# A decoder layer on one core: the first shared quarter moved between the last attention products, shared weights in four loads, reordered tail work

### What is the reference?

```python
x = x + attn(layernorm(x), W_Q, b_Q, W_K, b_K, W_V, b_V, W_O, b_O)       # 16 heads of 128, rotary, causal
x = x + mixer(layernorm(x), k, skip, ctx, ctx)                           # long convolution, 8 ranks x 16 filters
# feed-forward, on layernorm(x) as 2048 rows of 256:
combine = one_hot(top_k(softmax(x @ gate_w.T), 4)) weighted              # 16 experts, 4 per token
shared = silu_mul(x @ shared_gate_up.T, 704) @ shared_down.T             # 2 x 704 rows of weights
shared = shared * sigmoid(x @ shared_gate_vec.T)
sparse = sum over e of silu_mul(x @ w_gu[e].T, 176) @ w_d[e].T * combine[:, e]
x = x + shared + sparse
```

### What was edited?

Four things change. (1) The first shared quarter is now that of group 0 instead of group 2. Its turned tokens come from `again`, and its first gate and up products and its second gate product stand inside the drain's second step, with the turning of group 2's tokens after them. (2) `gus`, the shared gate and up weights, is loaded by four DMAs with a semaphore each, its columns in order of the units, and each part is split by ScalarE and VectorE inside the drain's first two steps. (3) All later shared units move by one or two places, the waits between up and down products change with them. (4) In the steps' mixer work the multiplies and sums are reordered, the destinations of the routing are made in a function of their own, and in the tail two additions of the slots' sums are moved behind others.

```diff
-TURNS = ((0, True), (1, True), (2, True), (0, False), (3, True), (1, False))
+TURNS = ((0, True), (1, True), (0, False), (2, True), (3, True), (1, False))
-SHARED_OF = (2, 0, 1, 3)
+SHARED_OF = (0, 2, 1, 3)
 # sync
             sp.wait_ge(v_ready, 2 * PAIRS * GROUPS)
-            sp.dma_start(gus_raw[:], gus_in).then_inc(gus_loaded, 16)
+            for q in range(PARTS):
+                sp.dma_start(gus_raw[:, :, gus_part(q)], gus_in[:, :, gus_part(q)]).then_inc(gus_loaded[q], 16)
 # TensorE, step(g, p)
+                if p == 1 and g == GROUPS:
+                    pe.wait_ge(back_added, 2 * (GROUPS - 1))
+                    token_turn(2)
                 if live(3):
 ...
                     transpose_probs(s, 0, live, order)
+                if p == 1 and g == GROUPS:
+                    shared_gate(0, 0)
 ...
                     weigh_values(s, p, 0, first)
                     between_weighings(g, p, live)
+                    if p == 1 and g == GROUPS:
+                        shared_rise(0, 0)
 ...
                 if p == 1 and g == GROUPS:
-                    pe.wait_ge(back_added, 2 * (GROUPS - 1))
-                    token_turn(2)
+                    pe.wait_ge(tl_done, CH * 3)
+                    token_turn(3)
+                    shared_gate(0, 1)
             attention(step)
 # TensorE, behind the drain
+            shared_rise(0, 1)
             token_logits(2, banks[0])
-            unit(0, 0)
-            unit(0, 1)
+            shared_gate(0, 2)
             pe.wait_ge(logit_taken, 3)
             cross_turn_v(last)
+            shared_rise(0, 2)
+            shared_down(0, 0)
             for j in range(2):
                 pe.wait_ge(vt_taken, 2 * last + j + 1)
                 cross_skip(last, j, banks[j])
+            shared_down(0, 1)
             pe.wait_ge(skip_taken, 2 * GROUPS)
             conv(0, 3)
-            unit(0, 2)
+            unit(0, 3)
             conv(3, 5)
 ...
 # ScalarE, step(g, p)
-                        if i == 2 and p == 1 and g == GROUPS:
-                            root((g - 2) * GB, (g - 1) * GB)
+                        if i == 1 and g == GROUPS and p < 2:
+                            if p == 1:
+                                root((g - 2) * GB, (g - 1) * GB)
+                            gus_high(2 * p)
+                            if p == 0:
+                                gus_high(1)
+                        if i == 3 and g == GROUPS and p == 1:
+                            gus_high(3)
+                            shared_silu(0, 0)
 ...
+                if g == GROUPS and p == 0:
+                    tokens_high(2)
+                if g == GROUPS and p == 1:
+                    tokens_high(3)
+                    shared_silu(0, 1)
 # VectorE, beside and beside_scored
+                if g == GROUPS and p == 0:
+                    tokens_again(0)
+                    gus_low(0)
                 if g == GROUPS and p == 1:
-                    token_moments(2 * GB, 3 * GB)
                     tokens_normal(2)
-                    tokens_low(2)
-                    for q in range(PARTS):
-                        ...
+                    gus_low(2)
+                    gus_low(3)
+                    shared_mult(0, 0)
+                    tokens_low(3)
 ...
+                if p == 0 and g == GROUPS:
+                    dve.wait_ge(back_added, 2 * (GROUPS - 1))
+                    token_moments(2 * GB, 3 * GB)
+                    gus_low(1)
+                    tokens_low(2)
 ...
                     cross_mult(h, f + 1, banks[1])
+                    cross_sum(h, f)
+                    cross_mult(h, f + 2, pt_bank)
                     cross_sum(h, f + 1)
-                    cross_mult(h, f + 2, pt_bank)
                     cross_mult(h, f + 3, banks[1])
+                    if p == 4 and h > 0:
+                        route_dest(h - 1)
 # VectorE, the tail
-                for nth, j in {1: ((0, 3), (0, 0)), 2: ((0, 1), (0, 2)), 3: ((1, 3), (1, 0), (1, 1)),
-                               4: ((1, 2), (2, 3), (2, 0)), 5: ((2, 1),)}.get(i, ()):
+                for nth, j in {1: ((0, 3), (0, 0)), 2: ((0, 1), (0, 2), (1, 3)), 3: ((1, 0), (1, 1), (1, 2)),
+                               4: ((2, 3),), 5: ((2, 0),)}.get(i, ()):
                     combine(nth, j)
             dve.wait_ge(comb_done, comb_at(SUMS - 1, GROUPS - 1))
             shared_add(GROUPS - 1)
+            combine(SUMS - 1, 1)
             combine(SUMS - 1, 2)
```

More of the change, by code:

```diff
@@ L51, with gus_part, gus_parts @@
 SUM_ORDER = (3, 0, 1, 2)
-TURNS = ((0, True), (1, True), (2, True), (0, False), (3, True), (1, False))
+TURNS = ((0, True), (1, True), (0, False), (2, True), (3, True), (1, False))
 TURN_AT = (2, 2, 0, 1, 0, 1)
-TURN_OF = {True: (0, 1, 2, 4), False: (3, 5)}
-SHARED_OF = (2, 0, 1, 3)
+TURN_OF = {True: (0, 1, 3, 4), False: (2, 5)}
+SHARED_OF = (0, 2, 1, 3)
 SHARED_AT = (0, 1, 1, 0)
+def gus_part(q):
+    return slice(q * SBLK * 128 // PARTS, (q + 1) * SBLK * 128 // PARTS)
+def gus_parts(i):
+    return -(-min(2 * i + 2, SBLK) * PARTS // SBLK)
 EARLY = EXPERTS // 2
@@ L311, in decoder @@
         consts_loaded = sem("consts_loaded")
-        gus_loaded = sem("gus_loaded")
+        gus_loaded = [sem(f"gus_loaded{q}") for q in range(PARTS)]
         gue_loaded = sem("gue_loaded")
@@ L329, in decoder @@
         logit_taken = sem("logit_taken")
-        warmed = sem("warmed")
         top_done = sem("top_done")
         run_zero = sem("run_zero")
-        run_done = sem("run_done")
         hits_ready = sem("hits_ready")
@@ L336, in decoder @@
         rank_taken = sem("rank_taken")
-        dest_made = sem("dest_made")
         dest_ready = sem("dest_ready")
@@ L341, in decoder @@
         weight_step = sem("weight_step")
-        weight_ready = sem("weight_ready")
-        table_step = sem("table_step")
         slot_ready = sem("slot_ready")
@@ L520, in _ @@
                     sp.dma_start(ys[j][:, i], rows.rearrange("(b p) d -> p b d", b=GB)).then_inc(ys_loaded[i][j], 16)
-            for j in (0, 1, 3, 2):
+            for j in (0, 3, 1, 2):
                 if j < GROUPS - 1:
@@ L726, in beside_free, with shared_block, shared_gate, shared_rise @@
                     pe.wait_ge(y_taken, FILTERS * h + 4 * (p - 4) + (1, 4, 3)[i])
+            def shared_block(blk, o, q):
+                f = slice(blk * 128, (blk + 1) * 128)
+                return product3_at(o[:], [(gus_hi[:, c, f], gus_lo[:, c, f], th[q][:, c, :], tl[q][:, c, :])
+                                       for c in range(CH)])
+            def shared_gate(k, i):
+                n, q = k * SCH + i, SHARED_AT[k]
+                if k == 0:
+                    pe.wait_ge(gus_lo_done, gus_parts(i))
+                if n == 0:
+                    pe.wait_ge(s_taken, 2 * PAIRS * GROUPS)
+                if i == 0:
+                    pe.wait_ge(tl_done, CH * ((2, 3, 5, 4)[k] + 1))
+                if n > 1:
+                    pe.wait_ge(sg_done, n - 1)
+                    if i == 1:
+                        pe.wait_ge(hm_done, n - 1)
+                if k == GROUPS - 1 and i < 2:
+                    pe.wait_ge(eh_done, SLOTS - 1 + i)
+                shared_block(2 * i, banks[2 + shared_bank(k, i)], q).then_inc(gate_ready, 1)
+            def shared_rise(k, i):
+                n, q = k * SCH + i, SHARED_AT[k]
+                if n == 0:
+                    pe.wait_ge(pt_taken, 2 * PAIRS * GROUPS)
+                if n == 1:
+                    pe.wait_ge(zt_taken, 2 * PAIRS * GROUPS)
+                if k == GROUPS - 1 and i < 2:
+                    pe.wait_ge(eht_taken, SLOTS - 1 + i)
+                    pe.wait_ge(rest_lo_done, SLOTS - 1 + i)
+                elif n > 1:
+                    pe.wait_ge(hm_done, n - 1)
+                shared_block(2 * i + 1, banks[4 + shared_bank(k, i)], q).then_inc(upb_ready, 1)
+            def shared_up(k, i):
+                shared_gate(k, i)
+                if i < SCH - 1:
+                    shared_rise(k, i)
             def step(g, p, live, first):
@@ L967, in _ @@
             token_ranks(2, banks[1])
+            unit(0, 4)
             pe.wait_ge(rank_taken, 3)
[L969 to L972, removed]
+            conv(5, 9)
+            unit(0, 5)
             conv(9, 12)
[L974 to L977, removed]
+            unit(1, 0)
             conv(12, FILTERS)
-            unit(1, 0)
+            unit(1, 1)
             pe.wait_ge(y_taken, FILTERS * GROUPS)
             cross_back(last)
-            unit(1, 1)
-            shared_up(1, 2)
+            unit(1, 2)
+            shared_up(1, 3)
             pe.wait_ge(back_added, 2 * GROUPS)
             token_turn(4)
-            shared_down(1, 1)
+            shared_down(1, 2)
             token_logits(last, banks[0])
-            unit(1, 3)
+            unit(1, 4)
             token_ranks(last, banks[1])
-            unit(1, 4)
             unit(1, 5)
@@ L1026, in _ @@
                 if s == SLOTS:
```

(81 more changed lines are left out.)

### What does the profiler show before the change?

One profiled execution on the slowest core, in us unless ns is written; L12 is line 12 of the kernel. 1 busy time (PEld: TensorE's weight loads), 2 busy tenths in 40 slices (PEclk: granted clock), 3 DMA queues, 4 the chain that ended last, 5 costly groups with the idle time before them and its releaser, 6 DMA issues.

```text
span 959.3 us, 19521 instructions
## 1 busy us (share of the span) xinstructions
PE 918.1 (96%) x6337; PEld 826.4 (86%) x6337; DVE 779.6 (81%) x1700; ACT 436.9 (46%) x1225; POOL 500.0 (52%) x384
## 2 busy tenths in 40 slices
PE   6899999999999999999999999887999999999996
PEld 6789888989899888999888899776887799999985
DVE  6978877977887989887798978667677988888867
ACT  3656645454334653333564334442245544444430
POOL 1453424465453425777353677514725177777760
PEclk9999999999999999999999999989999999999999
DMA  7786389899157952303893231414152277777869
GB/s 269 255 341 235 133 304 392 312 403 357 44 181 255 399 189 97 111 24 122 297 356 116 88 111 57 135 73 205 57 210 75 59 124 132 128 132 128 131 116 311
DMA packets 74641, 179.09 MB, mean 187 GB/s; under 512 B 7728, under 2 KB 41392, under 8 KB 73392
## 3 DMA queue, kind: packets, MB, share of 16 engines
q1 hardware_dynamic: 60096, 158.80, 45.8%
q0 software_dynamic: 14448, 19.05, 12.2%
HBM read 98.35 MB, written 79.47 MB: 185 GB/s over the span
## 4 chain that ended last, share of the span: by engine, by line
PE 80%; DVE 13%; issue 3%; DMA 2%; ACT 2%; SPq 0%; DVEq 0%; POOLq 0%; ACTq 0%
PE bank L542 11%; PE bank L544 11%; PE bank L543 10%; PE bank L797 6%; PE bank L622 5%; PE bank L930 4%; PE bank L608 3%; PE bank L777 3%; PE bank L781 3%; PE bank L779 3%; PE bank L645 3%; PE bank L647 2%; PE bank L646 2%; PE bank L888 2%; PE bank L898 2%
## 5 line engine op out<-in xcount | busy, mean ns | idle before, releaser
L1281 POOL TENSOR_TENSOR z_lo<-prob_t,z_hi 128x512 fp32r<-128x512 f32 x64 | 82.0, 1289 | 194.5 <-ACT z_hi L1153 170.0
L1487 DVE SCALAR_TENSOR_TENSOR turn<-bank,bqk,trig 128x1024 f32<-128x1024 f32 x128 | 161.3, 1278 | 23.3 <-PE bank L544 20.8
L1376 POOL DMA_INDIRECT sums<-ysb,token_at x79 | 123.0, 1557 | 61.9 <-DMA sums<-ysb,token_at 30.1
L1313 POOL TENSOR_TENSOR rot<-turn 128x512 f32<-128x512 f32 x64 | 98.2, 1535 | 105.5 <-DVE turn L1487 89.2
L1139 ACT COPY prob_t<-bank 128x512 f32<-128x512 f32 x64 | 37.5, 586 | 154.4 <-PE bank L608 154.4
L542 PE MATMUL bank<-xt_hi,w_hi 128*128 128x512 f32 x256 | 105.3, 411 | 2.4 <-DVE xt_lo L1451 1.7
L1105 ACT ACTIVATE prob<-prob,negmax 128x128 f32<-128x128 f32 x256 | 99.1, 388 | 2.5 <-DVE negmax L1472 2.4
L544 PE MATMUL bank<-xt_hi,w_lo 128*128 128x512 f32 x256 | 100.1, 391 | 0.0
L543 PE MATMUL bank<-xt_lo,w_hi 128*128 128x512 f32 x256 | 99.6, 389 | 0.0
L1116 ACT COPY v<-bank 128x512 f32<-128x512 f32 x64 | 37.6, 588 | 124.0 <-PE bank L544 122.8
L1343 POOL TENSOR_TENSOR kv<-c_t,v_t 128x512 f32<-128x512 f32 x64 | 75.9, 1213 | 24.4 <-ACT v_t L1073 16.8
(11 more groups left out here) (199 smaller groups left out, 2660.7 us busy)
## 6 DMA issues: line engine op xcount, KB each, us to landing
xs<-zeros SPq DMA_DIRECT2D x16, 2120.0 KB, 15.7
w_hi<-w_dram SPq DMA_DIRECT2D x24, 768.0 KB, 5.3
w_lo<-w_dram SPq DMA_DIRECT2D x24, 768.0 KB, 6.8
xe_all<-xs SPq DMA_DIRECT2D x79, 132.5 KB, 2.5
wo_hi<-wo_dram SPq DMA_DIRECT2D x26, 256.0 KB, 7.1
wo_lo<-wo_dram SPq DMA_DIRECT2D x26, 256.0 KB, 8.1
sums<-zeros SPq DMA_DIRECT2D x3, 2176.0 KB, 13.0
raw<-in_wqkv SPq DMA_DIRECT2D x16, 384.0 KB, 4.4
```

Source lines behind the costliest of these rows:

```text
L1281: nc.gpsimd.tensor_tensor(z_lo[h][:], prob_t[h][:], z_hi[h][:].bitcast(F32), ALU.subtract).then_inc(z_lo_done, 1)
L1313: nc.gpsimd.tensor_tensor(rot[m][1][:], turn[m][1], turn[m][2], ALU.add).then_inc(rot_pool, 1)
L1376: nc.gpsimd.indirect_dma_start(sums_dram[s % SUMS], bass.IndirectOffsetOnAxis(ap=token_at[:, s:s + 1], axis=0), ysb[s % YBUFS][:], None, c ...
L1487: last = nc.vector.scalar_tensor_tensor(turn_all[m][:, 2 * i:2 * i + 2, :], qk_bank[2 * m + i][:].unsqueeze(1).to_broadcast([128, 2, GT]), ...
```

### What were the times without the change?

| what | value |
|---|---|
| time, median of 3 runs | 962.55 us |
| the profiled execution's own time | 961.18 us |
| its span in the profile | 959.3 us |
| TensorE matmul (PE) busy | 918.1 us, 96% |
| TensorE weight load (PEld) busy | 826.4 us, 86% |
| VectorE (DVE) busy | 779.6 us, 81% |
| ScalarE (ACT) busy | 436.9 us, 46% |
| GpSimd (POOL) busy | 500.0 us, 52% |

### What did the forecast say?

TensorE bounds the kernel and no product is removed, so only its idle or slow time can be won. Terms: -5 - 2.5 + 1, some -7 us, giving 955.5 us, range 950 to 960.5.

### Faster or slower?

New time over old: 0.9954, so close to no change.

The changed kernel takes 957.02 us (median of five runs, 956.44 to 958.47), the kernel before 962.31 us beside it. The medians lie 5.3 us apart; the ratio of the executions' times is put at 0.9954, with a 95% interval of 0.9933 to 0.9976, which is 4.4 us, 2.3 to 6.4 us by the interval. The forecast was 955.5 us in a range of 950 to 960.5.

A forecast was written before the change was run, and what follows sets the result against it.

The forecast's parts named there:

- The hole in the drain: From 620 to 640 us, TensorE idle 7.4 us: moving shared blocks and turnings there saves about 5 us.
- the charge: In the drain, weight splits and a normalisation on ScalarE and VectorE sit inside the softmax chain: costs 1 us.
- the rival in which all land together and cost 3 us: Weight quarters land together at the end; ScalarE stalls before a probability copy, some 3 us; slower by over 0.2%: chance 0.07.
- The clock: In the drain, with the gap closed, the clock stays higher, worth 2 to 3 us of the slow matmuls.
- Behind the drain: From 650 to 670 us, 3.9 us idle stays about as large, as other fillers replace those taken away.
- The forecast's path to a slower time: Weight quarters land together, some 3 us; convolutions wait 6 us more on VectorE: near 965 us; slower by over 0.2%: 0.07.
- The reordered sums: In the full-attention steps, reordered sums and destinations bring nothing, as TensorE is busy all 10.00 of 10.00 us.
- The tail: At the kernel's end, set by the loads of the sums: its moved additions are worth nothing either way.

The follow-up runs named there:

- a run of the old order: Kernel before, order untouched, semaphores declared as in the changed kernel (five unused dropped, three added): 961.5 us, ratio 0.9998.

### Why was the prediction right, and which of its terms were not?

**Main cause.** The changed kernel is 5.3 us faster by the medians (957.02 against 962.31 us; the ratio of the executions is 0.9954, 0.9933 to 0.9976) because three shared products and a turning of tokens now run while TensorE used to stand idle between the last attention products, and because TensorE runs at the upper clock for more of the time. With these three products, their silu and their first multiply moved back behind the drain, in a variant of the changed kernel that issues its scatters later, the time rose from 958.08 to 962.32 us: 4.2 us. In the traces of these two it is 3.8 us at the drain's end, in parts: 4.2 us of products, less 1.8 us by which they delay the chain of softmax and weighing, plus 1.5 us of output products at the higher clock. The steps ahead of the drain are not the cause: with their reordering alone the kernel took 961.91 us against 961.74 us. The four loads of the weights, the reordered units behind the drain and the tail were not run by themselves.

**The hole in the drain, forecast at -5 us, less 1 us for what is added to the softmax chain: the work fits, the charge was too small.** TensorE was idle 7.4 of 20 us between 620 and 640 us. From the beginning of the drain to the first logit product it is 24.6 us before and 26.9 us after, with four products (5.5 us) and one turning (about 0.9 us) more in front of it: 4.1 us won in the profiled pair. But the idle time in this part only fell from 7.4 us (24.6 less 17.2 busy) to 5.6 us (26.9 less 21.3 busy), although three of the products and the turning, some 5.1 us, went in ahead of the last output products. So filling the hole brought 1.8 us net where -5 + 1 was forecast, and the chain grew by an estimated 3.3 us; the other 2.3 us of the 4.1 us are the clock, as 6.4 us of work more took only 4.1 us more of busy time. The three products with their silu and multiply delay the last output products by 1.8 us in the two traces that differ only in them, and some 0.7 us of it is ScalarE, which loads a table (1.28 us) and computes the silu (0.60 us) in front of the last copy of the weighed values. This is the term that was mis-sized. The quarters of the weights land in time: ScalarE waits 0.51 us for the second, and the rival in which all land together and cost 3 us did not come.

**The clock, forecast at -2.5 us: about that size, but the profiled pair alone does not show it.** From 620 to 640 us the granted clock was 0.66 and 0.83 before, and is 0.83 and 1.00 after, so more than half of the drain's first output products still run at 0.21 us each and the second ones at 0.12 us (the 0.21 us was read from two rows that start 0.35 us apart; the products behind them do stand 0.21 us apart). The clock falls elsewhere instead: it is 0.83 from 640 to 650 us and from 680 to 700 us, where it was 1.00, and over the whole execution it is 0.990 in both. But that execution of the kernel before lies above its kernel's mean: 35 executions had a mean granted clock of 0.9875, between 0.983 and 0.992, the five of the changed kernel, in another session, 0.9902. An estimate from the two means, counting a stretch at half clock as half lost, is up to 0.0027 x 958 = 2.6 us. In one and the same session the kernel with all of the change but the reordered steps had 0.9895 against 0.9875, up to 1.9 us of its 3.0 us. In what part of the kernel the clock is won was not separated. The matmuls of 512 columns stand 0.43 us apart from 641 to 644 us instead of 0.23 us. The Trainium skill, in "TensorE: Matmul & The Clock Gate", section "Wait — 56ns, not 53.3ns?", gives 426.7 ns from one such matmul to the next at 1.2 GHz and 215.7 ns at 2.4 GHz. The trace agrees with 0.43 us at the lower level, and with 0.23 us at the upper one it is a little longer.

**Behind the drain, forecast as unchanged: missed.** The idle time from 650 to 670 us fell from 3.9 us to none, as shared products now stand where TensorE waited for VectorE. Then TensorE, ahead of its old place, reaches the thirteenth convolution at 683.8 us and waits 4.4 us for GpSimd, which issues six scatters in front of the product that it needs; the convolutions behind the wait took 7.7 us instead of 5.3 us, as the first five of their twelve pairs of matmuls ran at the lower clock. Just before the first expert slot TensorE waits another 2.0 us, for the loads of routed rows, where it waited 1.1 us for VectorE before. From the first logit product to the first expert slot 6.4 us of work less stand in the list, but only 2.5 us are saved (119.7 against 117.2 us): the idle time there is 9.0 us instead of 8.3 us, and the granted clock 0.94 instead of 0.99. That gives back 3.9 of the 4.1 us in this pair. With the scatters issued behind the product the wait moved to the last group's tokens (3.06 us) and the time stayed at 958.08 us; with six scatters left out as well it fell to 952.61 us. Some four to five microseconds of what the change could bring are given back there. This is a wait that the page before does not show, since TensorE did not meet it: GpSimd was done at 692.3 us and asked at 693.7 us, 1.4 us in time. The forecast's path to a slower time had the convolutions wait 6 us for VectorE; they do wait, but for GpSimd.

**The reordered sums, forecast at nothing: not refuted by the time, but the reason was wrong.** "Busy 10.00 of 10.00 us" was true of the stretch that was read and not of all steps. In the fifth steps of groups 2 and 3 TensorE waited 0.97 us for VectorE, and now waits 0.27 us: 1.4 us in the trace. Alone it measured +0.2 us by the medians (-1.3 to +2.0 us by the interval), with a mean granted clock of 0.9855 against 0.9875, so a gain of that size cannot be told.

**The tail, forecast at nothing.** It was not tested by itself. From the last slot's gate and up product to the end it is 35.5 us before and 36.1 us after in the profiled pair, and 36.5 us in a run of the old order, so the difference is within what varies.

The sum of -7 us against -5.3 us is thus a good total partly by luck: the charge on the softmax chain was too small by about 2 us, and behind the drain nothing was booked, where 3.9 us of idle time went and a cost of 4 to 5 us for the scatters came, so that two terms that were not foreseen nearly cancel. The terms cannot be added up more finely than to a microsecond or two, since single executions spread by 6 us.

### What carries over to other kernels?

When work is moved into an idle stretch, TensorE arrives earlier at everything behind it: follow each of the other engines' lists from there and ask which product was ready only just in time, here a GpSimd product behind six scatters with 1.4 us to spare. A wait that comes from the total work of one engine can move when its list is reordered; here it went only when that work became less. And where executions spread by 6 us, a pair of profiles can place the gain wrongly: here all of it ahead of the drain, and none of it in the clock, as the profiled execution of the kernel before had a better clock than most. Move the one piece of work in question back, time it over many executions, and compare their mean granted clocks too.

### What did the runs show of the hardware?

- The granted clock falls in busy stretches too. In the kernel before it was 0.83 in this window, in which TensorE was busy throughout, as it was in the 10 us ahead of it; in the changed kernel the same window had 1.00.

```profile
340.00:350.00 10.00, 10.00 (x77) 9.83 (x78) 9.59 (x34) 1.54 (x3) 1.78 (x2) 0.83 0.11 38
```

```profile
340.00:350.00 10.00, 10.00 (x102) 9.71 (x101) 9.45 (x38) 2.77 (x5) 0.32 (x1) 1.00 0.33 114
```

That explains about 1.5 us of the 4.8 us by which the profiled execution after was ahead at the drain; the other parts are the long GpSimd product (1.6 us of waiting on TensorE), the load of the first constants (0.5 us) and the step part (1.3 us).

- One GpSimd product of 128x512, 1.68 us in five of the eight kernels' profiled executions, took 5.19 us in the other three, always at the same place in the third step. VectorE's two products of the same shape, which begin 0.13 to 0.14 us ahead of it in all eight, took 1.3 us together in these three and 2.4 us in the five, and the long product ends 1.1 us after VectorE's unbroken run of such instructions ends (53.07 and 54.19 us in the kernel before). So one of the two engines is slowed, and in the three it is GpSimd. Nothing tried here says what decides between them.
- A scatter of 128 rows holds GpSimd for 1.3 us from one to the next, and the next product came 2.7 us after the last one's issue (684.33 to 687.03 us), in other places of the two traces 2.6 to 3.5 us. The Trainium skill, in "DMA: Bandwidth & Descriptors", section "Anatomy of one DMA", gives 2.0 us plus the bytes over 436 KB per us for a transfer issued by GpSimd. For 128 rows of 265 floats an estimate by it is 2.3 us, somewhat less than the 2.6 to 3.5 us of the traces, which decide.
